# A recurrent four-layer model on eight cores: query normalisation folded into the output norm, with TensorE's ones summing half of the query squares

## The chip, the cores and the metric

One program runs on the 8 cores of one Trainium2 chip. The metric is the device time of the slowest core, in microseconds (us). Four batch rows are shared out to eight cores, so that two cores hold one row of 512 tokens with 256 features; each core's work has the same shape.

## The reference, cut to what matters

The model has four layers, each a token mixer and a feed-forward part with layer norms and residuals between them. The change touches the first three.

First layer: a state-space scan and two of eight experts. Its step size is a softplus:

```python
dt = softplus(dt_x @ W_dt.T + b_dt)
h = exp(dt * A) * h + dt * B_t * x_t          # 16 states for each of 256 features
y_t = (h * C_t).sum(states)
```

Second layer: a gated delta rule with 8 query and key heads and 16 value heads of 128, and an MLP with packed 4-bit weights:

```python
q, k = l2_norm(silu(conv(x Wq))), l2_norm(silu(conv(x Wk)))   # t / sqrt(sum(t*t) + 1e-6)
S = S * a_t;  u = (v_t - k_t S) * b_t;  S = S + k_t u;  o_t = (q_t / sqrt(128)) S
o = rms_norm(o) * rms_w                                        # o * rsqrt(mean(o*o) + 1e-6)
y = (silu(x Wg) * o) @ Wo
```

The output o_t is linear in q_t and is then divided by its own root mean square: a factor on q_t cancels there but for the 1e-6. With |q| standing for the sum of squares of a raw query plus 1e-6, rms_norm(o) of a normalised query equals the raw output over sqrt(mean(o*o) + 1e-6 * 128 * |q|).

Third layer: linear attention with 16 heads and two of sixteen experts. Fourth layer: latent attention and two experts.

## The kernel before, in words

Each engine has its own instruction stream; semaphores tie them. TensorE (PE) multiplies and turns tiles, ScalarE (ACT) evaluates functions and evicts, VectorE (DVE) does elementwise work, GpSimd (POOL) does masks, products and unpacking, SyncE (SP) issues the loads.

**Layer starts.** `norm_rows` (L110) makes normalised rows on VectorE, `turn_rows` (L135, matmuls at L141) turns them on TensorE into feature-major tiles, and `keep_turned` (L145) evicts them on ScalarE.

**First layer**, `mamba_and_experts` (L262). TensorE multiplies the input projection (L318), the step-size projection and the router scores, then the first expert's gate (L360). For each of two feature tiles, ScalarE's `small` makes exp(-|z|), VectorE's `small` makes its 1 + e and a four-term series of the logarithm (`log1p_small`, L71), ScalarE takes the logarithm, and VectorE's `join` (`log1p_join`, L78: five operations over 128x512, three of which choose between series and logarithm) and a few more give the step size. `hidden(0)` is the first expert's product. Then 32 turns: POOL and VectorE form B products (L515), VectorE scans (L617), TensorE sums over states (L334). SP issues code loads first, then the small weights, and one semaphore stands for all of them.

**Second layer**, `delta_rule_and_mlp` (L671). Gate rows (L843) and decay sums (rows of sums, ending at L1561) come once. Then four groups `gi` of four value heads and two query and two key heads; tokens go in CH = 4 chunks of 128. A group's parts:

- Projections by TensorE (L865, gate L876), causal convolutions on VectorE (`conv`, L1590, three taps after a first one on ScalarE), silu on ScalarE (L1226). Tiles 0 and 1 are keys, 2 and 3 queries, 4 to 7 values.
- Key squares are summed on VectorE (L1799) and folded into rates: `key_sums` (L1806 to L1809, once a group, the group's time mark) and `value_rates` (L1814, 16 columns).
- Queries: ScalarE squares them (L1231), TensorE multiplies ones by them (`squares`, L960), ScalarE takes logarithm and exponential (L1359, L1362), VectorE multiplies (`norm`, L1820).
- Grams (L892), decay factors (ScalarE, L1264 to L1270), `build_l` (L1604, L1608) and `build_a` (L1617 to L1625, whose last operation clamps the decay G from below), POOL's masks (L1450, L1456), TensorE's turn (L908) and POOL's copies into a compact tile (L1479).
- Two solves, `inverse(0)` for chunks 0 and 1 and `inverse(1)` for chunks 2 and 3. Each has levels s = 0 to 6: TensorE L934, L920, L924; VectorE masks the product (L1634 at level 0, L1639 above) and subtracts (L1653). The order of the work around the levels is written out by hand: the functions `middle_first(s)`, `beside_first(s)`, `beside_second(s)` of each engine say what it does between two steps of level s. In the first solve these are grams, convolutions and unpacking; in the second the state chain (read of the state by keys, L1035, by queries; value tokens, L1703) and the MLP (L972, L988).
- The tail: for each chunk VectorE takes the output times the gate, ScalarE squares it, TensorE multiplies ones by the squares (`out_norm`, L1075), ScalarE makes rsqrt, VectorE multiplies (L1748), TensorE projects (L1085). The next group's first convolutions lie in it.
- MLP units: 4-bit codes come by DMA, are split on VectorE (`take_unit`, L205 and L206), looked up on ScalarE (L215 to L217) and finished on POOL (L226 to L236).

**Third layer**, `linear_attention_and_experts` (L1908), starts with the same turning, then the mixer's input products (L2020).

Of the kernel before, what the change touches and what calls it, by code (L numbers as in the profile page):

```python
# [12 lines left out]
ALU = mybir.AluOpType  # L13
# [3 lines left out]
P = 128  # L17
BATCH, CORES = 4, 8
B, S, D = 1, 512, 256
CH = S // P  # L20
# [114 lines left out]
def turn_rows(pe, g):  # L135

    sig = g["ln_sig"]
    for t in range(NT):
# [3 lines left out]
    last.then_inc(sig["turned"], 1)  # L142

# [118 lines left out]
def mamba_and_experts(nc, g, d, E, M, weights, packed):  # L262
# [7 lines left out]
    with ExitStack() as ctx:  # L270
        sb = lambda n, s, t=F32: ctx.enter_context(nc.sbuf_tensor("ma_" + n, s, t))
        eb = lambda n, s, t=F32: ctx.enter_context(nc.sbuf_tensor("e0_" + n, s, t))
        sig = signals(nc, ctx, "ma", "load xp_ps xp dt_ps az ez w lz rz dt u b_bc c_bc da dbx h hc y_used yd turned rows0 rest1 rows1 rest2 rows2 b_row na "
# [7 lines left out]
        yd, wz, lz = sb("yd", [P, K2, S]), sb("wz", [P, K2, S]), sb("lz", [P, K2, S])  # L281

# [12 lines left out]
        pairs = [late[0], (wx[:], d["ma_wx"]), (wdt[:], d["ma_wdt"]), (bdt[:], d["ma_bdt"]), (na[:], d["ma_alog"]), (dp[:], d["ma_d"])]  # L295
# [4 lines left out]
        with nc.Block() as block:  # L300
            @block.sync
            def _(sp):
                load_codes(sp, packed, d, 0)
# [9 lines left out]
            def _(pe):  # L313
                turn_rows(pe, g)
                pe.wait_ge(sig["load"], 16 * len(pairs))
# [3 lines left out]
                last.then_inc(sig["xp_ps"], 1)  # L319
                pe.wait_ge(sig["xp"], 1)  # L320
                for k in range(K2):
                    pe.matmul(y_ps[k][:], wdt[:, k, :], xp[0:R, :], start=True, stop=True).then_inc(sig["dt_ps"], 1)
                for t in range(CH):
                    for k in range(K2):
                        last = pe.matmul(ps[DOWN][:, t * E:(t + 1) * E], xn_fm[:, k, t * P:(t + 1) * P], router[:, k, :], start=(k == 0), stop=(k == K2 - 1))
                last.then_inc(ex["lg"], 1)
# [98 lines left out]
            def _(act):  # L425
                norm_deviation(act, g, norm, g["ln_sig"])
                act.preload_act_table_set("natural_log_exp_and_others")
                act.wait_ge(sig["load"], 16 * len(pairs))
# [3 lines left out]
                keep_turned(act, g)  # L432
                for unit in range(EARLY_UNITS):
                    halve_unit(act, packed, unit)
# [3 lines left out]
                act.activation(rows[BC, :], xp[BC, :], ACT.Copy).then_inc(sig["rows0"], 1)  # L438

                def small(k):  # L440
# [4 lines left out]
                    act.activation(az[:, k, :], az[:, k, :], ACT.Exp, scale=-1.0).then_inc(sig["ez"], 1)  # L445

# [20 lines left out]
                small(0)  # L467
                act.wait_ge(sig["rest1"], 1)
                act.activation(mid[BC, :], rest[BC, :], ACT.Copy).then_inc(sig["rows1"], 1)
                small(1)  # L470
# [5 lines left out]
                logarithm(0)  # L476
                act.wait_ge(sig["rest2"], 1)
                act.activation(rows[0:2 * NS, :], rest[BC, :], ACT.Copy).then_inc(sig["rows2"], 1)
                logarithm(1)
                row_of_b(0)  # L480
# [37 lines left out]
            def _(dve):  # L518
# [4 lines left out]
                dve.memset(rep[:], -1.0).then_inc(ex["set"], 1)  # L523
                norm_rows(dve, g, norm)
# [13 lines left out]
                def routing():  # L538

                    dve.wait_ge(ex["neg"], 1)  # L540
                    dve.wait_ge(ex["set"], 4)
# [17 lines left out]
                def small(k):  # L559

                    dve.wait_ge(sig["ez"], k + 1)
                    dve.tensor_scalar(wz[:, k, :], az[:, k, :], 1.0, None, ALU.add).then_inc(sig["w"], 1)
                    dve.wait_ge(sig["w"], k + 1)
                    log1p_small(dve, st, az[:, k, :], dt[:, k, :])
# [43 lines left out]
                join(0)  # L608
                hidden(0)
                join(1)  # L610
# [60 lines left out]
def delta_rule_and_mlp(nc, g, d, following, packed):  # L671
# [22 lines left out]
    with ExitStack() as ctx:  # L694
# [107 lines left out]
        with nc.Block() as block:  # L802
# [29 lines left out]

            @block.tensor
            def _(pe):
                turn_rows(pe, g)

                def gate_rows():

# [2029 lines left out]
```

## Time and profile before

| | us |
|---|---|
| median of 3 runs (lowest to highest) | 888.31 (887.66 to 889.12) |
| the profiled execution | 888.8 |
| its slowest core (6), span | 887.1 |
| all cores, spans | 882.0 to 887.1 |

The granted TensorE clock was 0.951 to 0.957 on the mean over a core's span. All rows below are of core 6, in us from the start of its span. In the timeline a row is the start, the length, engine, line, operation, tiles written and read, shape and count; in brackets stands how long the engine had been idle before it and what released it. Neighbouring instructions of one line are drawn together, and x4 says how many.

### The profile page before, as it was taken

The numbers are of one execution on the slowest core, as the hardware profiler recorded it, in microseconds if no ns is written. First come the engines' busy times: TensorE is split into PE (matmuls) and PEld (weight loads), VectorE is DVE, ScalarE is ACT, GpSimd is POOL, SyncE is SP. The second block draws the span as 40 slices with busy tenths as digits, with TensorE's granted clock in tenths as the row PEclk, the third lists the DMA queues.
The fourth block names the chain that finished last, engine by engine and source line by source line (L and its number), as shares of the span: only waits on it lengthen the run. The fifth ranks groups of instructions, "written<-read, shape, count | busy, mean of one in ns | idle before, by whom it ended". The sixth has DMA issues, their size and how long they took to land. (4 is left out here: it accounts for less than half of the span.)

```text
span 887.1 us, 12452 instructions; the slowest of 8 cores (882.0 to 887.1 us)
## 1 busy us (share of the span) xinstructions
PE 777.6 (88%) x4067; PEld 587.8 (66%) x4067; DVE 643.5 (73%) x1449; ACT 478.8 (54%) x964; POOL 283.1 (32%) x354
## 2 busy tenths in 40 slices
PE   3779976379899998999989999899698999899998
PEld 1334434256797767977669876698466887667777
DVE  5999987778777986779876698755535666568862
ACT  3766623866458664587645686533333343445551
POOL 0164420547757463555545545400110000000000
PEclk9989996789999999999999999999898999799999
DMA  6100004000100103001020030000199200300000
GB/s 164 61 1 0 1 0 126 25 0 25 72 25 1 48 1 97 25 1 48 1 96 24 1 105 1 0 2 1 29 378 296 110 1 1 107 1 0 1 2 12
DMA packets 17439, 41.99 MB, mean 47 GB/s; under 512 B 7392, under 2 KB 8960, under 8 KB 15328
## 3 DMA queue, kind: packets, MB, share of 16 engines
q1 hardware_dynamic: 15712, 30.86, 11.7%
q0 software_dynamic: 1664, 10.34, 3.3%
q8 instruction: 33, 0.54, 0.2%
q14 instruction: 30, 0.25, 0.1%
HBM read 36.67 MB, written 0.26 MB: 42 GB/s over the span
## 5 line engine op out<-in xcount | busy, mean ns | idle before, releaser
L1590 DVE SCALAR_TENSOR_TENSOR dr_qkv<-bank,dr_cw,dr_qkv 128x511 f32<-128x511 f32 (+2 forms) x96 | 71.2, 746 | 2.0
L1298 ACT ACTIVATE dr_X<-bank 128x256 f32<-128x256 f32 x96 | 35.9, 385 | 52.3 <-PE bank L920 52.1
L934 PEld LDWEIGHTS bank<-dr_W,dr_X 128*128 128x128 f32 x384 | 49.2, 191 | 22.0 <-DVE dr_W L1639 16.4
L865 PE MATMUL bank<-xn_fm,dr_wq 128*128 128x512 f32 x128 | 62.9, 616 | 0.0
L515 POOL TENSOR_TENSOR ma_dbx<-ma_u,ma_b_row 128x512 f32<-128x512 f32 x32 | 43.1, 1352 | 53.2 <-DVE ma_h L617 34.7
L934 PE MATMUL bank<-dr_W,dr_X 128*128 128x128 f32 x384 | 52.0, 278 | 7.9 <-DVE dr_W L1639 7.9
L1479 POOL COPY dr_Lc<-dr_L 128x256 f32<-128x256 f32 x96 | 53.6, 608 | 0.0
L1985 PE MATMUL bank<-e_part,e_w 128*128 128x512 f32 (+1 forms) x200 | 52.7, 407 | 0.4 <-DVE shared L2178 0.4
L334 PE MATMUL bank<-ma_hc,ident 128*128 128x512 f32 x64 | 36.3, 653 | 12.0 <-DVE ma_hc L582 12.0
L617 DVE TENSOR_TENSOR_SCAN ma_h<-ma_da,ma_dbx 128x512 f32<-128x512 f32 x32 | 45.6, 1424 | 1.5 <-POOL ma_dbx L515 0.4
L1653 DVE TENSOR_TENSOR dr_Yb<-dr_Ya,bank 128x256 f32<-128x256 f32 x48 | 20.3, 422 | 32.2 <-PE bank L934 31.7
L1985 PEld LDWEIGHTS bank<-e_part,e_w 128*128 128x128 f32 (+1 forms) x200 | 36.8, 192 | 8.9 <-DVE shared L2178 1.3
L2073 ACT ACTIVATE e_hp<-shared 128x512 fp32r<-128x512 f32 (+1 forms) x25 | 15.8, 633 | 47.6 <-DVE shared L2178 47.6
L1639 DVE TENSOR_TENSOR dr_W<-bank,dr_same 128x256 f32<-128x256 f32 x96 | 37.4, 417 | 4.2 <-PE bank L924 3.1
L2432 POOL MEMSET mla_wv<- 128x512 f32 x1 | 0.5, 526 | 112.0 <-POOLq L49 112.0
L865 PEld LDWEIGHTS bank<-xn_fm,dr_wq 128*128 128x128 f32 x128 | 23.5, 199 | 17.5 <-issue 17.1
L2175 DVE TENSOR_TENSOR shared<-shared,bank 128x512 f32<-128x512 f32 (+1 forms) x25 | 17.2, 688 | 24.4 <-PE bank L1985 23.2
L972 PE MATMUL bank<-xn_fm,nv_wgt 128*128 128x256 f32 x128 | 34.3, 393 | 0.0
L972 PE MATMUL bank<-xn_fm,nv_wup 128*128 128x256 f32 x128 | 34.2, 391 | 0.0
L1450 POOL TENSOR_SCALAR_AFFINE_SELECT dr_L<-dr_L 128x512 f32<-128x512 f32 x16 | 10.6, 663 | 73.7 <-DVE dr_L L1608 73.7
L2011 PE MATMUL bank<-e_w,e_hp 128*128 128x256 f32 (+1 forms) x200 | 32.0, 304 | 1.0 <-DVE e_hp L2127 1.0
L1085 PE MATMUL bank<-dr_wo,dr_o 128*128 128x256 f32 x128 | 30.7, 383 | 2.3 <-DVE dr_o L1748 1.2
(404 smaller groups left out, 2218.1 us busy)
## 6 DMA issues: line engine op xcount, KB each, us to landing
e_w<-in_e_w POOLq DMA_DIRECT2D x4, 1328.0 KB, 18.8
dr_wq<-in_dr_wq SPq DMA_DIRECT2D x4, 1024.0 KB, 5.7
e_w<-in_e_w POOLq DMA_DIRECT2D x1, 2560.0 KB, 27.1
e_w<-in_e_w SPq DMA_DIRECT2D x1, 2048.0 KB, 13.8
dr_wg<-in_dr_wg SPq DMA_DIRECT2D x4, 512.0 KB, 6.6
dr_wo<-in_dr_wo SPq DMA_DIRECT2D x4, 512.0 KB, 4.3
mla_wo<-in_mla_wo SPq DMA_DIRECT2D x1, 2048.0 KB, 11.6
mla_wqn<-in_mla_wqn SPq DMA_DIRECT2D x1, 1536.0 KB, 7.2
```

The costliest lines, as they stand in the source:

```text
L334: pe.matmul(y_ps[k][:], ident[:], hc[:, i % 4, :], start=(n == 0), stop=(n == NS - 1)).then_inc(sig["y_used"], 1)
L515: pool.tensor_tensor(dbx[:, i % 4, :], u[:, k, :], b_row[:, n % 3, :], ALU.mult).then_inc(sig["dbx"], 1)
L617: dve.tensor_tensor_scan(h[:, i % 2, :], da[:, i % DA, :], dbx[:, i % 4, :], 0.0, ALU.mult, ALU.add).then_inc(sig["h"], 1)
L865: last = pe.matmul(ps[TILE[i]][:], wq[:, k, i * P:(i + 1) * P], xn_fm[:, k, :], start=(k == 0), stop=(k == K2 - 1))
L934: last = pe.matmul(ps[WB[j]][:, HW + q * P:HW + (q + 1) * P], X[:, j, q, :], W[:, j, of_pair(q)], start=True, stop=True)
L972: last = pe.matmul(ps[MLP][:, n * HS:(n + 1) * HS], w_[:, gi % 2, k, f * P:(f + 1) * P], xn_fm[:, k, z_ * HS:(z_ + 1) * HS], start=(k == 0 ...
L1298: act.activation(X[:, j].rearrange("p q n -> p (q n)"), ps[XB[j]][:, 0:HW], ACT.Copy).then_inc(sig["xt"], 1)
L1479: pool.tensor_copy(Lc[:, j, s - 1, :].rearrange("p (h n b) -> p h n b", h=HG, n=1 << s), L[:, c].rearrange("p h (b two n) -> p h two n b", ...
L1590: ins = dve.scalar_tensor_tensor(out=qkv[:, i, n:], in0=ps[TILE[i]][:, 0:S - n], scalar=cw[:, i, 3 - n:4 - n], in1=qkv[:, i, n:], op0=ALU. ...
L1639: dve.tensor_tensor(blocks(W[:, j]), blocks(ps[WB[j]][:, 0:HW]), bc(same[s - 1][:], 2, 1 << s), ALU.mult).then_inc(sig["w"], 1)
L1985: last = pe.matmul(ps[2 * (u % 2) + n][0:rows(u), :], l, r, start=(i == 0), stop=(i == len(terms) - 1))
L2011: last = pe.matmul(half_bank(4, t), part_, w2[0:rows(u), u, :], start=(u == 0 and t % 2 == 0 and n == 0), stop=(u == NU - 1 and n == 1), s ...
```

## The change: what it does

1. **Spare matmuls.** `stay_busy` multiplies ones by the identity into an unused bank, 128 columns each. `turn_rows` gets 11 ahead and 5 behind in the first layer, 14 and 5 in the second and third; group 0 gets 26 ahead of its first solve.
2. **First layer's head.** The input projection's weights are loaded first, with a semaphore of their own; the codes of unit 0 are issued by ScalarE. ScalarE evicts the turned rows before it waits for the loads, unpacks less ahead of the projections, and makes 1 + e (`sums`), the second tile's first series term (`series_begin`) and a mask (`choice`, positive where e is over 1/64). VectorE's join takes one predicated copy in place of three operations; `hidden(0)` comes after both joins. The router scores are split: tiles 0 and 1 ahead of the step-size matmuls, 2 and 3 behind.
3. **Queries aren't normalised.** Squares, ones-matmuls, logarithms, exponentials and products of that step are gone; grams and decayed queries use the raw ones. In the second solve ScalarE squares both query tiles in place, scaled so that they enter as 1e-6 * 128 * 128 * q * q, once the decayed queries and grams are done. They are added to the output's squares under the ones: for chunks 0 and 1 by VectorE (`with_query`), for chunks 2 and 3 by TensorE, with two more matmuls of 256 columns each into the same bank. The bias of the logarithm becomes 128e-12.
4. **Moved work in the second layer.** The clamps of G (`floors`) go from `build_a` to level 3 of the first solve; `value_rates` from level 6's middle to level 1's side; the state's zeros from VectorE to POOL; the key's read of the state waits for three value chunks, not four. The next group's `conv(0)` goes behind `gate(3)`.
5. **Group 0's head.** Silus of both query tiles follow those of the keys before the token turning, so one change of ScalarE's table is left of the later ones; decay exponentials follow it; all four convolutions run before the rows of sums; grams run before the decay rows. POOL finishes one unit at first, one after the second mask, two after the decayed queries, while ScalarE unpacks the last two at levels 3 and 5 and VectorE splits them at 2 and 4.

The diff, cut to its core (each @@ line names the engine's stream):

```diff
-def turn_rows(pe, g):
+def turn_rows(pe, g, ahead=0, behind=0):
...
+def stay_busy(pe, g, n, bank=7):
+    for i in range(n):
+        pe.matmul(g["ps"][bank][:, 0:P], g["ones"][:], g["ident"][:], start=True, stop=True)
...
@@ first layer: TensorE @@
-                turn_rows(pe, g)
-                pe.wait_ge(sig["load"], 16 * len(pairs))
+                turn_rows(pe, g, 11, 5)
+                pe.wait_ge(sig["wx_in"], 16)
...
@@ first layer: ScalarE @@
+                def sums(k):
+                    act.wait_ge(sig["ez"], k + 1)
+                    act.activation(wz[:, k, :], az[:, k, :], ACT.Copy, bias=1.0).then_inc(sig["w"], 1)
+                def series_begin(k):
+                    act.activation(dt[:, k, :], az[:, k, :], ACT.Copy, scale=-0.25, bias=1.0 / 3.0).then_inc(sig["tail"], 1)
+                def choice(k):
+                    if k == 0:
+                        act.wait_ge(ex["set"], 5)
+                    act.activation(mask[:, k, :], az[:, k, :], ACT.Relu, bias=least[:, 0:1]).then_inc(sig["mask"], 1)
...
@@ first layer: VectorE's join @@
-                    log1p_join(dve, st, az[:, k, :], wz[:, k, :], lz[:, k, :], dt[:, k, :])
+                    e, w_, ln_w, series = (t[:, k, :] for t in (az, wz, lz, dt))
+                    st.link(dve.scalar_tensor_tensor(out=w_, in0=w_, scalar=1.0, in1=e, op0=ALU.subtract, op1=ALU.subtract))
+                    st.link(dve.tensor_tensor(w_, ln_w, w_, ALU.subtract))
+                    dve.wait_ge(sig["mask"], k + 1)
+                    st.link(dve.copy_predicated(series, mask[:, k, :].bitcast(mybir.dt.int32), w_))
...
                 join(0)
+                join(1)
                 hidden(0)
-                join(1)
...
@@ second layer: TensorE @@
-                    def squares(i):
-                        pe.wait_ge(sig["sq"], at("sq", i - KG + 1))
-                        pe.matmul(ps[TILE[i]][:], ones[:], sq[:, i % 2, :], start=True, stop=True).then_inc(sig["ss"], 1)
...
                         if c == 0:
-                            pe.wait_ge(sig["vt"], at("vt", CH))
+                            pe.wait_ge(sig["vt"], at("vt", CH - 1))
...
                     def out_norm(c):
-                        pe.wait_ge(sig["osq"], at("osq", c + 1))
-                        pe.matmul(ps[OSS[c]][:], ones[:], osq[:, c % 2, :], start=True, stop=True).then_inc(sig["oss"], 1)
+                        if c < CH // 2:
+                            pe.wait_ge(sig["osum"], at("osum", c + 1))
+                            pe.matmul(ps[OSS[c]][:], ones[:], osq[:, c % 2, :], start=True, stop=True).then_inc(sig["oss"], 1)
+                        else:
+                            pe.wait_ge(sig["qq"], at("qq", 1))
+                            four = ps[OSS[c]][:].rearrange("p (k two n) -> p k two n", k=KG, two=2)
+                            for k in range(KG):
+                                pe.matmul(four[:, k], ones[:], bc(qkv[:, KG + k, c * P:(c + 1) * P], 1, 2), start=(k == 0), stop=False,
+                                          skip_group_check=True)
+                            pe.wait_ge(sig["osq"], at("osq", c + 1))
+                            pe.matmul(ps[OSS[c]][:], ones[:], osq[:, c % 2, :], start=False, stop=True, skip_group_check=True
+                                      ).then_inc(sig["oss"], 1)
...
-                    gram(0, False).then_inc(sig["kk_ps"], 1)
-                    squares(2)
...
-                    squares(3)
...
+                    else:
                         pe.wait_ge(pre["crow"], 1)
                         decay_rows(0, 0)
                         decay_rows(0, 1)
+                        stay_busy(pe, g, 26, 2)
...
@@ second layer: ScalarE @@
+                    def query_squares():
+                        act.wait_ge(sig["qg"], at("qg", CH))
+                        act.wait_ge(sig["kk_ps"], at("kk_ps", CH))
+                        both = qkv[:, KG:QK, :].rearrange("p k n -> p (k n)")
+                        act.activation(both, both, ACT.Square, scale=P * EPS ** 0.5).then_inc(sig["qq"], 1)
...
-                    st.link(act.activation(p, p, ACT.Ln, scale=1.0 / P, bias=eps[:, 0:1]))
+                    st.link(act.activation(p, p, ACT.Ln, scale=1.0 / P, bias=oeps[:, 0:1]))
...
@@ second layer: VectorE @@
-                    dve.memset(state[:], 0.0).then_inc(sig["s"], 1)
...
+                    def floors(c):
                         dve.tensor_scalar(flat(G[:, c]), flat(G[:, c]), LEAST, None, ALU.max).then_inc(sig["g"], 1)
...
                         elif s == 1:
                             build_l(2)
+                            value_rates()
...
                             build_a(3)
+                            floors(3)
...
                     def middle_first(s):
-                        if s == 6:
-                            value_rates()
+                        if s == 3:
+                            for c in range(CH - 1):
+                                floors(c)
+                        elif s == 6:
...
+                    def with_query(c):
+                        dve.wait_ge(sig["osq"], at("osq", c + 1))
+                        dve.wait_ge(sig["qq"], at("qq", 1))
+                        four = osq[:, c % 2, :].rearrange("p (k two n) -> p k two n", k=KG, two=2)
+                        dve.tensor_tensor(four, four, bc(qkv[:, KG:QK, c * P:(c + 1) * P], 2, 2), ALU.add).then_inc(sig["osum"], 1)
...
-                    norm(2)
-                    norm(3)
```

## Rows read from the trace of the kernel before

**Rows 1.** The page, core 6: busy table; the group of L1590 (us, mean ns)
```profile
PE 777.6 (88%) x4067; PEld 587.8 (66%) x4067; DVE 643.5 (73%) x1449; ACT 478.8 (54%) x964; POOL 283.1 (32%) x354
...
L1590 DVE SCALAR_TENSOR_TENSOR dr_qkv<-bank,dr_cw,dr_qkv 128x511 f32<-128x511 f32 (+2 forms) x96 | 71.2, 746 | 2.0
```

**Rows 2.** Windows: busy us of each engine, then TensorE's granted clock, DMA share, GB/s
```profile
core 6: us, PE busy (x) PEld busy (x) DVE busy (x) ACT busy (x) POOL busy (x), PEclk, DMA share, GB/s
148.00:152.00 4.00, 4.00 (x8) 1.93 (x8) 2.67 (x12) 0.91 (x4) 0.00 (x0) 0.50 0.80 281
336.00:340.00 4.00, 3.92 (x15) 3.41 (x16) 2.72 (x6) 1.91 (x2) 0.00 (x0) 0.57 0.97 372
451.00:459.00 8.00, 7.61 (x46) 6.86 (x46) 5.93 (x14) 3.58 (x7) 0.37 (x1) 0.79 0.53 206
```

**Rows 3.** Timeline, first layer: start us, us, engine, line, op, out<-in, [idle before <-releaser]
```profile
28.12 3.75 PE L360 MATMUL bank<-xn_fm,e_w 128*128 128x512 f32 x4 [1.76 <-DMA e_w<-in_e_w]
...
34.12 0.69 DVE L82 TENSOR_TENSOR ma_wz<-ma_wz,ma_dt 128x512 f32<-128x512 f32 x1
...
46.33 2.21 DVE L617 TENSOR_TENSOR_SCAN ma_h<-ma_da,ma_dbx 128x512 f32<-128x512 f32 x1 [0.40 <-POOL ma_dbx L515]
```

**Rows 4.** Timeline, second layer's start: rows made, gate rows multiplied
```profile
140.84 1.38 DVE L126 TENSOR_SCALAR s_mix<-x_res,ln_mv,ln_rstd 128x256 f32<-128x256 f32 x4
...
144.83 3.60 PE L843 MATMUL bank<-nv_acc,xn_fm 128*128 128x32 f32 x16 [1.55 <-ACT xn_fm L150]
```

**Rows 5.** Timeline, group 0's start, up to the second level of the first solve
```profile
160.85 0.28 DVE L1561 CAST dr_crow<-nv_hid 32x256 bf16<-32x256 f32 x1
...
170.63 2.73 DVE L1608 TENSOR_SCALAR dr_L<-dr_L,dr_br 128x128 f32<-128x128 f32 x4
...
174.88 2.07 PE L960 MATMUL bank<-dr_sq,ones 128*128 128x512 f32 x2 [8.57 <-ACT dr_sq L1231]
...
178.70 0.88 DVE L1608 TENSOR_SCALAR dr_L<-dr_L,dr_br 128x128 f32<-128x128 f32 x4
...
182.14 0.75 DVE L1634 TENSOR_TENSOR dr_W<-bank,dr_lmask 128x256 f32<-128x256 f32 x2
...
189.51 1.16 PE L934 MATMUL bank<-dr_W,dr_X 128*128 128x128 f32 x8 [1.85 <-DVE dr_W L1639]
```

**Rows 6.** Timeline, group 0 later: level 2 of the first solve, level 1 of the second
```profile
195.79 1.33 PE L934 MATMUL bank<-dr_W,dr_X 128*128 128x128 f32 x8 [2.30 <-DVE dr_W L1639]
...
226.48 0.71 PE L924 MATMUL bank<-dr_Ya,dr_Lc 128*128 128x128 f32 x4 [1.76 <-POOL dr_Lc L1479]
```

**Rows 7.** Timeline, group 0's end and group 1's start
```profile
294.09 1.02 PE L960 MATMUL bank<-dr_sq,ones 128*128 128x512 f32 x2
...
305.96 0.63 DVE L1625 TENSOR_SCALAR dr_G<-dr_G 128x512 f32<-128x512 f32 x1
...
306.97 1.16 PE L934 MATMUL bank<-dr_W,dr_X 128*128 128x128 f32 x8 [0.99 <-DVE dr_W L1639]
```

**Rows 8.** Timeline, group 1, level 6 of the first solve
```profile
327.69 6.19 POOL L1479 COPY dr_Lc<-dr_L 128x256 f32<-128x256 f32 x12
...
331.41 2.50 DVE L1814 TENSOR_TENSOR dr_be_all<-dr_be_all,dr_kr 128x16 f32<-128x16 f32 x1
...
332.59 1.05 PE L934 MATMUL bank<-dr_W,dr_X 128*128 128x128 f32 x8
...
336.08 1.47 PE L908 MATMUL bank<-ident,dr_L 128*128 128x128 f32 x8 [2.44 <-DVE dr_Y L1653]
```

**Rows 9.** Timeline, group 1, second solve
```profile
347.79 1.10 PE L1035 MATMUL bank<-dr_state,dr_qkv 128*128 128x256 f32 x4 [1.54 <-DVE dr_vtok L1703]
```

**Rows 10.** Timeline, third layer's start
```profile
640.50 1.98 PE L141 MATMUL bank<-ident,s_mix 128*128 128x128 f32 x8 [6.46 <-DVE s_mix L126]
...
643.75 5.38 PE L2020 MATMUL bank<-xn_fm,shared 128*128 128x512 f32 x8 [1.27 <-ACT xn_fm L150]
```

**Rows 11.** The source line L1806, all four groups: ns min/median/max, first and last start
```profile
L1806 DVE TENSOR_SCALAR dr_kr<-dr_kss x4: 171/172/172, 167.7 to 525.1; 128x8 f32<-128x8 f32 x4
```

More of the change, by code:

```diff
@@ L142, in turn_rows @@
     last.then_inc(sig["turned"], 1)
+    stay_busy(pe, g, behind)
 def keep_turned(act, g):
@@ L272, in mamba_and_experts @@
         eb = lambda n, s, t=F32: ctx.enter_context(nc.sbuf_tensor("e0_" + n, s, t))
-        sig = signals(nc, ctx, "ma", "load xp_ps xp dt_ps az ez w lz rz dt u b_bc c_bc da dbx h hc y_used yd turned rows0 rest1 rows1 rest2 rows2 b_row na "
+        sig = signals(nc, ctx, "ma", "load wx_in tail mask xp_ps xp dt_ps az ez w lz rz dt u b_bc c_bc da dbx h hc y_used yd turned rows0 rest1 rows1 rest2 rows2 b_row na "
                                      "order up_silu up_sg")
@@ L319, in _, with scores @@
                 last.then_inc(sig["xp_ps"], 1)
+                def scores(tiles):
+                    for t in tiles:
+                        for k in range(K2):
+                            last = pe.matmul(ps[DOWN][:, t * E:(t + 1) * E], xn_fm[:, k, t * P:(t + 1) * P], router[:, k, :],
+                                             start=(k == 0), stop=(k == K2 - 1))
+                    return last
+                pe.wait_ge(sig["load"], 16 * len(pairs))
+                scores((0, 1))
                 pe.wait_ge(sig["xp"], 1)
@@ L322, in _ @@
                     pe.matmul(y_ps[k][:], wdt[:, k, :], xp[0:R, :], start=True, stop=True).then_inc(sig["dt_ps"], 1)
[L323 to L326, printed above, removed]
+                scores((2, 3)).then_inc(ex["lg"], 1)
                 def reduce(i):
@@ L431, in _ @@
                 act.mul(na[:], na[:], -1.0).then_inc(sig["na"], 1)
-                keep_turned(act, g)
-                for unit in range(EARLY_UNITS):
-                    halve_unit(act, packed, unit)
+                halve_unit(act, packed, 0)
                 act.wait_ge(sig["xp_ps"], 1)
@@ L523, in _ @@
                 dve.memset(rep[:], -1.0).then_inc(ex["set"], 1)
+                dve.memset(least[:], -1.0 / 64.0).then_inc(ex["set"], 1)
                 norm_rows(dve, g, norm)
@@ L1129, in _ @@
                     k_tok(1)
-                    if gi == 0:
+                    if gi:
+                        mlp_down(gi - 1, 1)
+                    gram(0, False).then_inc(sig["kk_ps"], 1)
+                    pe.wait_ge(sig["kt"], at("kt", 1))
+                    gram(1, False).then_inc(sig["kk_ps"], 1)
+                    if gi:
+                        mlp_down(gi - 1, 2)
+                    else:
                         pe.wait_ge(pre["crow"], 1)
@@ L1440, in _ @@
             def _(pool):
-                pool.wait_ge(pre["crow"], 1)
-                for u in range(EARLY_UNITS, NEXT):
-                    finish_unit(pool, packed, 0, u)
+                pool.wait_ge(pre["cum"], 1)
+                finish_unit(pool, packed, 0, EARLY_UNITS)
                 for gi in range(NG):
@@ L1485, in _ @@
                     first_columns(0)
+                    if gi:
+                        pool.wait_ge(sig["qs"], at("qs", 0))
+                        pool.wait_ge(sig["s"], at("s", 0))
+                    pool.memset(state[:], 0.0).then_inc(sig["s"], 1)
                     upper(0)
                     upper(1)
+                    if gi == 0:
+                        finish_unit(pool, packed, 0, EARLY_UNITS + 1)
                     lower(2)
@@ L1493, in _ @@
                     decayed_queries((2, 3))
+                    first_columns(1)
                     if gi == 0:
@@ L1505, in _ @@
                 norm_rows(dve, g, row_norm)
-                dve.memset(qb[:], float(-0.5 * np.log(128.0)))
+                dve.memset(oeps[:], P * EPS * EPS)
                 for s in range(1, LV):
@@ L1859, in _ @@
                     gate(3)
+                    if more:
+                        dve.wait_ge(sig["cw_in"], 16 * (gi + 2))
+                        conv(0, then)
                     if more:
```

130 lines of the change are left out of this document (61 added, 69 removed).

## The prediction, made before the kernel ran

> **What bounds the kernel now.** The page's first part [rows 1] has TensorE busy 88% of the slowest core's span, and the chain of waits ends in it: what counts is what TensorE does and the places where it stands. The clock that it was granted comes next: at the second layer's start and in two dips inside delta-rule groups it is near the lower of its two levels (1.2 of 2.4 GHz), 0.50, 0.57 and 0.79 [rows 2]. Then the timeline, wait by wait. In the first layer TensorE waits for expert weights, and VectorE is the long engine to the second scan [rows 3]; the second layer starts cold [rows 4]; group 0 of the delta rule stands 8.57 us until ScalarE has made query squares [rows 5], with short stalls later [rows 6]; a steady group pays one square pass and one clamp in its head [rows 7], a stalled VectorE operation at level 6 [rows 8] and a wait for value tokens [rows 9]. A group takes (525.1 - 167.7) / 3 = 119.1 us on the average [rows 11]. The fourth layer isn't touched.
>
> The sum is made against the profiled execution, 888.8 us, which is 0.5 above the median of the runs.
>
> **The first layer: -4.3.** VectorE loses two full operations for each of two tiles in the join (the predicated copy), and the expert product moves behind the second join: five operations of 0.69 [rows 3] = 3.45. The first state products may be made before the scan, whose wait is 0.40 for the first and as much for its partner: -0.8 more. So the scan at 46.33 starts near 42.1. Bounds: one tile's share and the moved product, -2; and all eight operations out or over on ScalarE (8 x 0.69 = 5.5) with the 1.76 of idle before the expert matmuls gone, -7. I take the lower half since the eight need ScalarE to be free. The weights come through queues that the same bytes fill in another order: 0.
>
> **The second layer's start: -1.5.** Its gate rows run 3.60 at a clock of 0.50 [rows 2, 4]; warm, half, -1.8. Of the 14 matmuls ahead of the turning (0.47 each cold: 3.75 for four instructions, two to a matmul, is 1.88 for 512 columns) some reach past the first made tile: +0.3. Bounds -1.8 to +1.5 (all cold, all in the way).
>
> **Group 0's head: -8.1.** The squares and their 8.57 of idle go, and with them ScalarE's second and third table changes and the norm products on VectorE. What is late next is my reconstruction. The decay row is ready at 161.1 now [rows 5]; four convolutions of 0.75 [rows 1] now stand before it: 164.1, less the 1.5 that the layer starts earlier, 162.6; decay rows and grams take it to about 163.7. Then the 26 matmuls: cold 12.2, warm 6.1; two thirds cold 10.2, so 173.9, and the turned tile and first W follow near 174.3 instead of 182.14. That is -7.8, of which 1.5 is counted already: -6.3. All warm -10.1, all cold -4.2. The stall before the second level, 1.85 [rows 5], goes with clamps and a unit moved: -1.8, between 0 and -1.85.
>
> **Group 0 later: -4.9.** Level 2 idles 2.30 [rows 6]; of it the moved unit gives 1.5, the rest stays, for POOL still finishes a unit where VectorE scales L (2.73 against 0.88 undisturbed [rows 5]). Warmer from the start -0.7; level 6 without its small product -0.7; the wait for POOL's copy, 1.76 [rows 6], -1.7 (POOL has two units' work less ahead of it); value tokens -1.0; clamps at level 3 +0.4; two adds of query squares in VectorE's second solve +0.35.
>
> **Groups 1 to 3: -10.3.** The product of 16 columns at L1814 takes 2.50 and ends with POOL's copies, 327.69 + 6.19 = 333.88 against 331.41 + 2.50 = 333.91 [rows 8]. TensorE is free at 332.59 + 1.05 = 333.64 and goes on at 336.08, 2.44 late. Moved to level 1, where POOL has one mask operation at most, it costs 0.3. So -2.3 x 3; the clock dips behind it (4 us at 0.57: 1.7; 8 us at 0.79: 1.7 [rows 2]) -1.7 x 2; the key read no longer waits for the last value chunk (1.54 idle [rows 9]; one of the two remaining token products' time, about 0.6, is left to wait) -1.0 x 3. At the boundary two square passes of 1.02 leave the head [rows 7], 1.7 as neighbours overlap, and the same 1.7 comes back in the tail: **the titled edit**, four extra matmuls of 256 columns in the ones, is one for one in columns, but TensorE has no idle in the tail that hides it. The clamps (0.63 each) leave VectorE's head and its 0.99 of wait [rows 7]: net -0.25 x 3, and -0.26 x 3 at level 3's own start. Against it +0.3 x 3 for the moved product, +0.4 x 3 for the clamps at level 3, +0.35 x 2 for the adds, +1.7 for the last group's tail, which has no next head. -6.9 - 3.4 - 3.0 - 0.75 - 0.8 + 0.9 + 1.2 + 0.7 + 1.7 = -10.3. The bounds of the uncertain ones: the adds and clamps hidden altogether (-3), or at their full price, three clamps of 0.63 and two adds of 0.69 on the path, 3.3 a group (+7). ScalarE's one square over 1024 columns (below 2) lies in its 46% of idle; POOL's memset of the state in its 68%.
>
> **The third layer: +0.5.** TensorE's turning waits 6.46 for made rows [rows 10]; 14 cold matmuls are 6.6 and can start only with the layer's own program, near the wait's end, so they reach past it: +2.2; the router and gate matmuls, 5.38 cold, save 1.7 in warm clock. Bounds -1.7 to +2.5.
>
> **Sum:** -4.3 - 1.5 - 8.1 - 4.9 - 10.3 + 0.5 = -28.6; 888.8 - 28.6 = 860.2, less 0.5 to the median, less rounding: 860.
>
> **Rivals.**
> 1. *The stall at L1814 isn't its own*: VectorE's next two-input operation takes the wait over. Against it, the 96 convolution operations, many of them beside such copies, average 0.75 [rows 1]. It gives back 6.9 + 3.4 + 0.7 = 11.0: 871. Chance 0.10.
> 2. *The warm-ups don't warm* (the change doesn't do what it says): the clock rises only when real work comes, and the spare matmuls stand in the way. Second layer 3.0 worse (+1.5 for -1.5), group 0's head 4.2 for 6.3 and a further 2, third layer 2 worse, the rest of group 0 0.7 and some: +9.5, 869.5. For it: 0.50 for 4 us in which TensorE was busy throughout [rows 2]. Against: the matmuls are real 128-column products on the same engine. Chance 0.12.
> 3. *Slower: VectorE's new places wait for POOL.* L1814 took 2.50 where it would take some 0.43, 2.07 lost. The change puts 24 VectorE operations (four clamps, two adds, four groups) in other places; if each meets a copy run, 24 x 2.07 = 50, less 28.6: 909. It decides from 28.6 / 2.07, 14 of 24, on. Against: the clamp at 305.96 keeps 0.63 [rows 7], and a run of copies is 6.19 long among 119 us. Chance 0.03. The Trainium skill, SBUF — State Buffer, "Who interferes with whom", states the mechanism: VectorE and GpSimd share a pair of ports as an exclusive lock. By that rule the trace agrees in L1814's 2.50, which ends with POOL's run; it also says that a moved operation pays wherever POOL is at work.
> 4. *More is saved in the first layer and the head*: the first layer's -7 and the head's -10.1 come together with hidden adds, -28.6 - 2.7 - 3.8 - 1 = -36: 852. Chance 0.12.
> 5. The main case, 860, has the remaining 0.63; its own range, from the bounds above that are independent, is 853 to 867.
>
> **How the numbers follow.** A measurement of this kernel can tell 0.2%, 1.8 us, from no change. All cases but the third lie below 886.5, and of the third a part (few places meet a copy) is near nothing: faster 0.95, same 0.02, slower 0.03. The range leaves out the slower rival and the far half of either side: 850 to 871.
>
> **What would show it.** First W of group 0 near 170 (174.3 less the first layer's 4.3), no L960 rows and no idle of 8; the start of the second scan near 42; clock above 0.9 in the stretch of the gate rows and after level 6; the moved product below 1; the groups' average, from L1806 to L1806, near 112 where it was 119.1; the tail's ones matmuls at 256 columns without idle ahead of them. A clamp or add of 2 us or more speaks for the third rival; a gate-row stretch at 0.5 or a turning that starts later than its rows are made for the second; a long VectorE operation still ending with POOL's copies, under another line, for the first. Wrong altogether would be a wait on query squares in the tail, where TensorE has nothing else.

## The result, and the profile after

The changed kernel takes 863.25 us (median of 4 runs, 860.23 to 866.47) beside 887.98 of the kernel before: a ratio of 0.9722, 95% interval 0.9683 to 0.9762. 860 had been forecast, within 850 to 871. In some executions the cores of a die are granted a lower clock and the whole takes longer; every median and ratio here leaves those out. The profiled execution took 864.4; its slowest core is core 4.

```profile
span 862.6 us, 12791 instructions; the slowest of 8 cores (855.2 to 862.6 us)
PE 784.7 (91%) x4243; PEld 603.8 (70%) x4243; DVE 627.9 (73%) x1439; ACT 469.9 (54%) x947; POOL 281.5 (33%) x358
```

The busy part of the page, after. TensorE is busier in a shorter span [rows 1], in part with the spare matmuls. To see where the time went, each core's timeline was cut at the same events in both kernels: the second scan, the first made rows of each layer, and the first masked W of each solve. The table gives the median over the eight cores of each stretch, in us; all other kernels below were cut alike. "Solve 1" runs from the first W of a group's first solve to that of its second, "solve 2 and tail" from there to the next group's first W (in group 3 to the third layer's made rows).

| stretch | before | after | difference |
|---|---|---|---|
| start to second scan | 45.50 | 41.62 | -3.9 |
| to the second layer's made rows | 92.83 | 92.28 | -0.6 |
| to group 0's first W | 41.29 | 32.13 | -9.2 |
| group 0: solve 1 / solve 2 and tail | 38.59 / 79.31 | 38.58 / 77.83 | 0.0 / -1.5 |
| group 1 | 36.38 / 78.05 | 34.02 / 75.92 | -2.4 / -2.1 |
| group 2 | 36.38 / 78.97 | 34.02 / 75.92 | -2.4 / -3.0 |
| group 3 | 36.40 / 72.52 | 34.02 / 73.30 | -2.4 / +0.8 |
| third layer | 121.28 | 122.52 | +1.2 |
| fourth layer | 125.78 | 125.23 | -0.5 |
| whole span of the core | 884.47 | 857.37 | -27.1 |

Medians of stretches need not add up to that of the span. The median core gained 27.1, near the 28.6 of the sum; the slowest one only 24.5, since the cores now lie further apart.

The starts of the first and second layers, timeline of core 4 after:

```profile
27.56 3.75 PE L377 MATMUL bank<-xn_fm,e_w 128*128 128x512 f32 x4 [7.41 <-DMA e_w<-in_e_w]
...
42.79 2.20 DVE L666 TENSOR_TENSOR_SCAN ma_h<-ma_da,ma_dbx 128x512 f32<-128x512 f32 x1 [0.41 <-ACT ma_da L531]
...
133.69 4.99 PE L139 MATMUL bank<-ident,ones 128*128 128x128 f32 x28 [2.96 <-PEq L49]
...
136.82 1.38 DVE L126 TENSOR_SCALAR s_mix<-x_res,ln_mv,ln_rstd 128x256 f32<-128x256 f32 x4
138.52 1.12 PE L149 MATMUL bank<-ident,s_mix 128*128 128x128 f32 x8
...
141.03 0.22 ACT L1253 ACTIVATE dr_na<-dr_na 128x16 f32<-128x16 f32 x1 [3.95 <-DMA nv_acc<-in_c_tri]
...
142.61 1.94 PE L895 MATMUL bank<-nv_acc,xn_fm 128*128 128x32 f32 x16 [1.85 <-ACT xn_fm L159]
```

```profile
core 4: us, PE busy (x) PEld busy (x) DVE busy (x) ACT busy (x) POOL busy (x), PEclk, DMA share, GB/s
142.61:144.55 1.94, 1.94 (x17) 1.94 (x18) 0.00 (x0) 0.94 (x2) 0.00 (x0) 1.00 1.02 337
```

The second scan starts at 42.79 instead of 46.33 [rows 3], though the expert matmuls start only half a microsecond earlier (27.56 for 28.12). The gate rows take 1.94 where they took 3.60 [rows 4]: the granted clock of that stretch, the last line, is 1.00 instead of 0.50 [rows 2]. But ScalarE waited 3.95 us for a load, until 141.03, before it evicted the rows, which TensorE had turned by 139.64; the gate rows waited for that eviction.

Group 0's head, level 2 of its first solve and the start of its second solve (timeline, core 4):

```profile
161.99 7.61 PE L139 MATMUL bank<-ident,ones 128*128 128x128 f32 x52
...
170.08 0.86 DVE L1689 TENSOR_TENSOR dr_W<-bank,dr_lmask 128x256 f32<-128x256 f32 x2 [1.91 <-PE bank L960]
...
177.69 2.94 DVE L1660 TENSOR_SCALAR dr_L<-dr_L,dr_br 128x128 f32<-128x128 f32 x4
...
177.87 1.27 POOL L238 TENSOR_TENSOR nv_wup<-nv_wup,shared 128x512 f32<-128x512 f32 x1
...
182.31 2.04 PE L986 MATMUL bank<-dr_W,dr_X 128*128 128x128 f32 x8 [3.05 <-DVE dr_W L1694]
...
202.29 1.98 PE L928 MATMUL bank<-xn_fm,dr_wg 128*128 128x512 f32 x4 [1.27 <-ACT dr_gt L1316]
...
209.41 1.27 POOL L240 TENSOR_TENSOR nv_wdn<-nv_wdn,shared 128x512 f32<-128x512 f32 x1
...
209.91 2.66 DVE L1702 TENSOR_TENSOR dr_Ya<-ident,dr_W 128x256 f32<-128x256 f32 x2
...
215.65 1.33 POOL L240 TENSOR_TENSOR nv_wdn<-nv_wdn,shared 128x512 f32<-128x512 f32 x1
215.77 1.49 DVE L215 TENSOR_SCALAR nv_sg<-nv_code 128x512 int32<-128x512 int32 x1
```

First W is at 170.08, where 170 was forecast (over the cores 164.5 to 170.1; before, 178.0 to 182.1); no squares stand ahead of it. But scaling L still takes 2.94 beside GpSimd, TensorE's wait in level 2 of the first solve is 3.05 instead of 2.30 [rows 6], the gate matmuls wait for ScalarE at 202.29, and VectorE's operations are stretched at the second solve's start, where GpSimd now finishes units.

Level 6 of group 1 (timeline, core 4):

```profile
314.77 6.17 POOL L1526 COPY dr_Lc<-dr_L 128x256 f32<-128x256 f32 x12
319.50 1.05 PE L986 MATMUL bank<-dr_W,dr_X 128*128 128x128 f32 x8
320.20 0.81 DVE L1708 TENSOR_TENSOR dr_Y<-dr_Yb,bank 128x256 f32<-128x256 f32 x2 [0.35 <-PE bank L986]
320.77 1.06 PE L960 MATMUL bank<-ident,dr_L 128*128 128x128 f32 x8 [0.21 <-DVE dr_Y L1708]
```

TensorE's ones in the tail of group 0, the query squares first, and then the head of group 1 (timeline, core 4):

```profile
269.00 1.03 PE L1130 MATMUL bank<-dr_qkv,ones 128*128 128x256 f32 x4
269.86 1.02 PE L1133 MATMUL bank<-dr_osq,ones 128*128 128x512 f32 x2
...
285.68 0.66 PE L960 MATMUL bank<-ident,dr_L 128*128 128x128 f32 x4 [0.96 <-POOL dr_L L1497]
...
288.54 0.43 DVE L1689 TENSOR_TENSOR dr_W<-bank,dr_lmask 128x256 f32<-128x256 f32 x1 [1.06 <-PE bank L960]
```

The same turn of L in the kernel before (timeline, core 6) has no wait ahead of it:

```profile
297.98 0.60 PE L908 MATMUL bank<-ident,dr_L 128*128 128x128 f32 x4
```

The third layer's start (timeline, core 4):

```profile
614.23 5.78 PE L139 MATMUL bank<-ident,ones 128*128 128x128 f32 x28 [4.96 <-PEq L49]
615.24 1.48 DVE L126 TENSOR_SCALAR s_mix<-x_res,ln_mv,ln_rstd 128x256 f32<-128x256 f32 x4
619.84 1.12 PE L149 MATMUL bank<-ident,s_mix 128*128 128x128 f32 x8
...
622.23 3.67 PE L2081 MATMUL bank<-xn_fm,shared 128*128 128x512 f32 x8
```

TensorE goes on 0.21 us after level 6 instead of 2.44 [rows 8], beside the same copies. The ones over query squares follow without a gap. In the head of groups 1 to 3, where the square passes of queries had stood, TensorE now waits 0.96 us for the masked L, on every core; it had no wait there before. So the square passes had in part filled time in which TensorE would have waited. In the third layer the turning starts 3.1 us after the rows are made (615.24 + 1.48 = 616.72), held by the spare matmuls (over the cores 3.8 to 5.0 us after the first made row, where it had been 0.47); L2081 then takes 3.67 where L2020 took 5.38 [rows 10]. The moved product, the clamps and the adds of core 4, by source line:

```profile
L1882 DVE TENSOR_TENSOR dr_be_all<-dr_be_all,dr_kr x4: 170/170/1252, 180.5 to 517.4; 128x16 f32<-128x16 f32 x4
L1680 DVE TENSOR_SCALAR dr_G<-dr_G x16: 417/420/422, 188.6 to 527.6; 128x512 f32<-128x512 f32 x16
L1808 DVE TENSOR_TENSOR dr_osq<-dr_osq,dr_qkv x8: 680/680/682, 233.3 to 580.4; 128x512 f32<-128x512 f32 x8
```

The columns are shortest, median and longest in ns. The product takes 170 ns instead of 2.50 us except once, in group 0. On all eight cores no clamp takes more than 422 ns and no add more than 683.

### The profile page after: what moved, and what is told of

Read it like the earlier page. It is cut to its first block and busy times, and to the rows that moved or that the text cites. A ratio compares the mean times of both kernels' runs of the same rounds, so it can differ in the third digit from the quotient of the medians.

```text
span 862.6 us, 12791 instructions; the slowest of 8 cores (855.2 to 862.6 us)
## 1 busy us (share of the span) xinstructions
PE 784.7 (91%) x4243; PEld 603.8 (70%) x4243; DVE 627.9 (73%) x1439; ACT 469.9 (54%) x947; POOL 281.5 (33%) x358
## 5 line engine op out<-in xcount | busy, mean ns | idle before, releaser
L1526 POOL COPY dr_Lc<-dr_L 128x256 f32<-128x256 f32 x96 | 51.7, 586 | 0.0
L139 PE MATMUL bank<-ident,ones 128*128 128x128 f32 x160 | 27.3, 347 | 14.6 <-PEq L49 14.6
L1708 DVE TENSOR_TENSOR dr_Yb<-dr_Ya,bank 128x256 f32<-128x256 f32 x48 | 19.8, 420 | 26.8 <-PE bank L986 26.3
L139 PEld LDWEIGHTS bank<-ident,ones 128*128 128x128 f32 x160 | 26.3, 260 | 15.2 <-issue 15.2
```

The costliest lines, as they stand in the source:

```text
L139: pe.matmul(g["ps"][bank][:, 0:P], g["ones"][:], g["ident"][:], start=True, stop=True)
L1526: pool.tensor_copy(Lc[:, j, s - 1, :].rearrange("p (h n b) -> p h n b", h=HG, n=1 << s), L[:, c].rearrange("p h (b two n) -> p h two n b", ...
```

## The experiments

Most of them are read by a second table: the time from one level's subtraction on VectorE (L1653 before, L1708 after; at level 0 it is L1647 and L1702) to the next one's, which hardly varies between cores. In groups 1 to 3, in us:

| step | before | after |
|---|---|---|
| solve 1, level 0 to 1 | 6.59 | 5.31 (16 of 24) or 5.8 to 6.2 |
| level 1 to 2 | 3.68 | 3.79 |
| level 3 to 4 | 5.66 | 5.38 |
| level 5 to 6 | 7.95 | 5.71 |
| level 6 to solve 2's level 1, both steps | 8.65, or 10.3 in 14 of 24 | 8.65 in 24 of 24 |
| solve 2, level 1 to 2 | 7.48 | 6.62 |
| level 3 to 4 (the add) | 5.74 | 5.96, in group 3 5.74 |
| level 6 to the next group's level 0 | 41.94 | 42.51 |

**VectorE adds the query squares of chunks 2 and 3: the titled edit undone.**

```diff
-                        if c < CH // 2:
-                            pe.wait_ge(sig["osum"], at("osum", c + 1))
...
                     gate(2)
+                    with_query(2)
...
                     gate(3)
+                    with_query(3)
```

> The changed kernel, but VectorE adds the query squares of chunks 2 and 3 too (two more adds of 128x512 a group) and TensorE takes one ones-matmul a chunk. Theory A (TensorE has no idle in the tail, VectorE has little): four 256-column matmuls leave TensorE, 1.7 us a group, and two adds of about 0.7 us come before the ones-matmul, where they delay it. The tail changes by -1.7 to +1.4 us a group; I expect within 1 us a group, 860 to 867 in all. Rival B (the titled edit is what shortens the tail): steady groups 2 us longer, 110.2 becomes 112, and 871 in all. Rival C (the edit costs): steady groups 1.5 shorter, 857.

Against the kernel before it measured 0.9668 (0.9583 to 0.9754), too wide to tell it from the changed one. The steps do tell: only two stretches differ. Level 6 to the next group is 43.08 instead of 42.51, and the last group's second half is 72.12 instead of 73.30. So TensorE taking these squares, rather than VectorE adding them, is worth 0.57 us at each of three group boundaries and costs 1.18 in the last group: about -0.5 in all. Theory A held. Against the kernel before, though, with its 41.94, both ways lengthen the boundary: by 0.57 with the titled edit and by 1.14 without.

**No spare matmuls.** `stay_busy` loops over nothing.

> The changed kernel without any spare matmul. Theory A (they raise the clock): the gate rows of the second layer, 1.94 us with them, take 3.6 again; the clock in the 20 us before the first solve is lower; group 0's first W comes at about the same time, for 26 matmuls no longer stand before it, but its first levels run slower; the whole is 2 to 5 us longer, 866 to 869. Rival B (they only stand in the way): the turning in the second layer starts 1.3 us earlier and in the third 2 to 3 us earlier, the clock is no lower in the first solve, and the whole is 3 to 5 us shorter, 858 to 861.

0.9702 (0.9642 to 0.9761). The gate rows take 3.6 again. First W comes at nearly the same distance (31.92 for 32.13), but group 0's first solve takes 41.40 for 38.58, and the granted clock from 150 to 170 us is 0.57 to 0.84 over the cores, for 0.74 to 0.91. The third layer takes 121.24 instead of 122.52. The whole core is 1.3 longer, less than the 2 to 5 expected. Both theories hold at their places: A by 2.8 in group 0, B in the third layer, by an amount that a run below puts lower than this difference.

**The 16-column product back at level 6, and the product alone moved in the kernel before.**

```diff
                             build_l(2)
-                            value_rates()
...
                         elif s == 6:
+                            value_rates()
```

> The changed kernel with the product of 16 columns back in the middle of level 6. Theory A (its stall beside GpSimd's copies was worth 2.3 us a group and the clock's dip behind it more): it takes 2.5 us again in groups 1 to 3, level 5 to 6 takes 7.9 instead of 5.7, the dip comes back after it in most groups, 4 us a steady group: 875. Rival B (another operation stalls there in its place in the changed kernel, so nothing was won by the move): no difference, 863.

> The kernel before with only the product of 16 columns moved from level 6 to the side of level 1. Theory A: -2.2 us in level 5 to 6 of groups 1 to 3 and the clock's dip gone in most of them (1.7 each): 3 x 2.2 + 2 or 3 x 1.7 = -10 to -12, 877. Rival B (the stall moves to the next operation of VectorE): within 2 us of 888. Rival C (the dip has another cause than the stall, such as the work of the group's middle): -6.6 only, 881.5.

The first measured 0.9771 (0.9719 to 0.9822), core medians 8.4 above the changed kernel; the second 0.9894 (0.9848 to 0.9941), 7.3 below the kernel before, where 10 to 12 had been expected. Timeline of the first, core 6, group 1:

```profile
313.90 6.15 POOL L1526 COPY dr_Lc<-dr_L 128x256 f32<-128x256 f32 x12
317.45 2.62 DVE L1882 TENSOR_TENSOR dr_be_all<-dr_be_all,dr_kr 128x16 f32<-128x16 f32 x1
...
322.25 1.06 PE L960 MATMUL bank<-ident,dr_L 128*128 128x128 f32 x8 [2.56 <-DVE dr_Y L1708]
```

The product ends at 320.07 and GpSimd's run at 320.05: it waits for the rest of the run. Level 5 to 6 is 8.07 there, and 5.72 in the second kernel. A core-group is one group on one core, 24 of them in groups 1 to 3. The clock's dip behind the product comes in 5 of 24 in the first kernel, where most had been expected, in none of the second, in 14 before and in none after. So in these kernels the dip came only behind the idle time at level 6, which does not by itself bring it; what else decides, no run told. The second kernel lost 2.5 of its gain in group 0, where the second solve's first step went from 8.66 to between 9.6 and 11.3: TensorE waited 2.62 there for GpSimd's copy, instead of 1.76 [rows 6].

**The first layer alone in the kernel before.**

> The kernel before with the whole edit of the first layer and nothing else. Theory A (the second scan starts when VectorE has made both step sizes, and everything behind it moves with it): the second scan starts at 41.6 instead of 45.5 on the median core and the whole is 4 us shorter, 884. Rival B (what is won before the scans is given back in them, because GpSimd and TensorE bound the 32 turns): the scan is early but the second layer starts less than 2 us earlier.

0.9922 (0.9900 to 0.9944). Second scan at 41.39 for 45.50, the stretch behind it 92.04 for 92.83, everything further nearly as before: -5.0 on the median core. Theory A.

**Group 0's units where they were.**

```diff
-                        if gi == 0 and s in (3, 5):
-                            unpack_unit(act, packed, 0, NEXT + s // 2 - 1)
+                        if gi == 0 and 1 <= s <= NU - NEXT:
+                            unpack_unit(act, packed, 0, NEXT + s - 1)
```

> The changed kernel with ScalarE's and VectorE's work on group 0's last two MLP units back at levels 0 to 2 of the first solve; GpSimd's order stays. Theory A (group 0 gained nothing behind its head, because the units at levels 3 to 5 hold up ScalarE's gate evictions, so level 5 to 6 takes 7.25, and because GpSimd finishes them beside VectorE's operations of the second solve's start, 8.5): level 5 to 6 falls to 5.7, levels 0 to 2 become longer by up to 2, and the second solve's first step stays at 8.5, for GpSimd finishes the units where it did; group 0 changes by -1.5 to +1. Rival B (the unpacking has nothing to do with level 6): 7.25 stays.

0.9719 (0.9692 to 0.9746). Level 5 to 6 fell to 5.71, as A said, but level 0 to 1 rose from 5.2 to between 6.6 and 7.4 and level 1 to 2 from some 6.8 to between 8.0 and 9.5; the second solve's first step is 8.2 to 8.4. Group 0 is 1.3 longer: the new place is the better of two that both cost.

**The key read waits for four value chunks.** One line, `CH - 1` back to `CH`.

> The changed kernel, but the key's first read of the state waits for all four value chunks again. Theory A (the wait is worth what the step between levels 1 and 2 of the second solve lost, 7.48 to 6.62): that step takes 7.5 again in all four groups, +3.5 in all. Rival B (the step became shorter because the query read comes later or because VectorE is freer there): it stays at 6.6.

0.9753 (0.9721 to 0.9786). The step from level 1 to 2 of the second solve, 6.62 with the edit, is 7.48 in groups 1 to 3 on every core, and in group 0 7.48 on three cores and 8.95 to 10.4 on five: 0.87 a steady group, and 0.87 or 2.3 to 3.7 in group 0. The median core is 4.9 longer: theory A, and larger than the 3.5 expected.

**No spare matmuls in the third layer.**

> The changed kernel without the spare matmuls of the third layer alone. Theory A (they start only when the layer's program starts, reach past the made rows and cost more than the clock gives back): the third layer takes 121.2 us instead of 122.5 on the median core, as before the change, and the whole is 1.2 us shorter. Rival B (the difference between the kernels' third layers is noise of loads): the same 122.5.

0.9680 (0.9659 to 0.9702). The third layer's median is 121.28. But with spare matmuls the medians of other kernels here were 121.3 to 122.5, and single cores spread from 120.6 to 123.1. Over all kernels here the means are 121.90 with them (64 cores) and 121.44 without (48): they cost about 0.45, less than single cores differ by, and most of the 1.2 of the profiled execution was its own.

**GpSimd's finishing of group 0's last two units cut to 8 columns.** Part of the MLP's weights is left unfinished.

```diff
-    pool.tensor_tensor(to, to, v["hi4"][:, r_, :], ALU.add).then_inc(nv["v1"], 1)
+    pool.tensor_tensor(to[:, few], to[:, few], v["hi4"][:, r_, few], ALU.add).then_inc(nv["v1"], 1)
```

> The changed kernel, but GpSimd's four products and sums on each of group 0's last two MLP units cover 8 columns of 512 (the rest of these weights is left unfinished, so part of the MLP isn't computed). Theory A (group 0 gained nothing behind its head because these passes lie beside the second solve's start, where VectorE's operations with two inputs wait for them): the first step of group 0's second solve falls from 8.5 to the 6.6 of the other groups, its VectorE product from 2.66 to 1.1, and the whole by about 2 us. Rival B (group 0's step is long for another cause, the table change of ScalarE or a load): 8.5 stays.

0.9661 (0.9645 to 0.9678). The first step of group 0's second solve is 6.60 on every core, for 8.5. The timeline of core 3:

```profile
205.54 0.20 POOL L239 TENSOR_TENSOR nv_wdn<-nv_wdn,shared 128x8 f32<-128x8 f32 x1
...
207.41 1.14 DVE L1703 TENSOR_TENSOR dr_Ya<-ident,dr_W 128x256 f32<-128x256 f32 x2
207.44 0.58 POOL L241 TENSOR_TENSOR nv_wdn<-nv_wdn,shared 128x8 f32<-128x8 f32 x1
```

The two products that took 2.66 take 1.14 when GpSimd's passes are short; GpSimd's pass beside them takes 0.58, and the same kind of pass ahead of them 0.20. Theory A: 1.9 us of group 0 are this contention.

**The clamps back at the chunks' blocks.**

```diff
-                            floors(3)
...
                         last.then_inc(sig["a0"], 1)
+                        dve.tensor_scalar(flat(G[:, c]), flat(G[:, c]), LEAST, None, ALU.max).then_inc(sig["g"], 1)
```

> The changed kernel with the four clamps of the decay tile back at the end of each chunk's block at levels 0, 2 and 3. Theory A (moved clamps shorten the step from level 0 to 1, on the path of VectorE, by 0.8 to 1.3 us and cost nothing at level 3): 5.3 to 5.8 becomes 6.6 in groups 1 to 3, level 3 to 4 goes from 5.38 to 5.66 or stays, the whole is 3 to 5 us longer. Rival B (the head's step became shorter because the squares left): 5.3 stays, no difference.

0.9753 (0.9736 to 0.9769). Level 0 to 1 is 6.64 for 5.31 or 5.82, level 3 to 4 is 5.66 for 5.38, level 2 to 3 4.85 for 4.96; a first solve takes 35.50 for 34.02. The whole core is 4.3 longer. The clamps' move is worth about 1.5 us a group: theory A.

**A version from these findings, and the changed kernel beside it.**

```diff
-                turn_rows(pe, g, 14, 5)
+                turn_rows(pe, g)
...
-                        if c < CH // 2:
+                        if c < CH // 2 or gi == NG - 1:
...
+                keep_turned(act, g)
                 act.wait_ge(pre["load"], 16 * len(pairs))
...
-                keep_turned(act, g)
```

> A version from the findings: the changed kernel without the third layer's spare matmuls, with ScalarE evicting the turned rows of the second layer before it waits for loads, and in the last group VectorE adding the query squares of chunks 2 and 3 (TensorE in the other groups). By the runs so far: the last group's tail -1.2, the third layer -0.4 to -1.3, the second layer's start -0.5 to -1.5 on cores where the loads are late: 2 to 4 us below the changed kernel of the same call. Rival (the gate rows wait for the same loads, and the tails don't add up): within 1 us.

> The changed kernel once more, unaltered, beside the candidate on the same chip: 860 to 866, steady group 110, last group's tail 73.3.

858.75 us (858.28 to 861.32), 0.9674 (0.9655 to 0.9692), and 861.21 (861.11 to 863.77) for the changed kernel, 0.9695 (0.9675 to 0.9714). The medians lie 2.5 apart and the intervals overlap, so the gain as a whole is likely, not shown. Its parts stand in the traces: the last group 72.12 for 73.30, and from made rows to gate rows 3.6 to 4.1 on all cores, where the changed kernel had 4.0 to 6.1.

## Why the prediction was right, and where a step missed

**The first layer, -4.3:** -3.9 to the scan and -0.6 behind it; alone in the kernel before, -5.0. The sum of VectorE's removed operations came near; no run tells them from the other edits of this layer. **The second layer's start and group 0's head, -7.8 to first W:** -9.2. The clock half of the start is right (1.94 for 3.60), but the gate rows begin 4.66 after the made rows on the mean of eight cores, 3.82 before, so about half of the -1.5 was left; the way to first W gave more than the -6.3. That this is the squares' doing is read from the trace, where the idle of 8.57 [rows 5] is gone; no run tells it from the new order of the head. Spare matmuls in the head cost it next to nothing (31.92 without, 32.13 with) and save 2.8 behind it. **Level 0 to 1 in group 0, -1.8:** 7.46 became 5.22, -2.2.

**Group 0 later, -4.9: this step failed.** The two halves of group 0 gave -1.5 together, of which -2.2 is the step just named; the rest lost 0.7. Three terms missed. In level 2 of the first solve 1.5 was to be saved; the steps from level 1 to 3 became 1.3 longer (6.28 and 5.19 before, 6.77 and 6.08 after), and L is still scaled beside GpSimd (2.94). Level 6 was to gain 0.7; level 5 to 6 became 0.9 longer (6.31, now 7.25). The copy that TensorE waits for in the second solve was to give 1.7; that step gave 0.2 (8.66, now 8.50). The key read's term was there (0.87, and more on some cores when undone). What had been left out is that the moved work on units 4 and 5 lands beside other things: "POOL has two units' work less ahead of it" was right, and that work came to lie beside the second solve's VectorE operations (1.9, by the short finish) and ScalarE's share ahead of gate evictions (level 5 to 6 is 7.25, 5.72 with the units elsewhere: 1.5). It is the third rival's mechanism at a place that the rival didn't name. The Trainium skill, SBUF — State Buffer, "Who interferes with whom", has VectorE and GpSimd exclude each other on a shared pair of ports; the runs agree, with 2.66 against 1.14 for one pair of products and one product of 2.62 that ends with GpSimd's run. Of the 24 operations that the rival did name, none waited.

**Groups 1 to 3, -10.3:** -11.5. By terms: the product -2.2 a group for -2.3, and +0.1 at its new place for +0.3; the dips gone, 14 of them on 8 cores, 1.75 a core of 1.7 each, where two had been forecast; the key read -0.87 for -1.0; the adds +0.22 in level 3 to 4 for +0.35; the last group's tail +1.65 (its half +0.78, with -0.87 in it) for +1.7. The first mis-sized term is the clamps: forecast near nothing (-0.25 and -0.26 for leaving, +0.4 for arriving), measured -1.5 a group, about 4 in all. Two of them, 0.63 each, were on VectorE's path in full ahead of level 1, and their new place has slack.

**The titled edit**, with the squares that it replaces, is the second mis-sized term. Four matmuls for two square passes were taken as one for one, nothing at a boundary. Measured, a boundary became 0.57 longer (42.51 for 41.94): the passes had in part filled a wait for the masked L, which now stands open at 0.96, and their price in the tail is paid in full. Whether the move of `conv(0)` has a share in the 0.57, no run tells. With first W as the cut, 1.13 more a group is lost in the head, between first W and its subtraction (0.68 before, 1.81 after), and 0.57 less ahead of it. So the edit is worth about -0.5 against VectorE adding the same squares, and it is no gain at a boundary against the kernel before.

**The key sums** come 112.6 to 113.6 apart on the average over the cores, where 112 was forecast. **The third layer, +0.5:** +0.45 on the means.

The first rival fell with the changed kernel and the one that moves the product alone: nothing else stalled in its place. The second fell at the second layer and group 0, where the clock rises; its cost side was right in the third layer. The fourth was right only in that the head gave more than forecast, 1.4 where it had 3.8. That the total came so near is in part luck: the miss in group 0 (5.6) and the boundaries were covered for the most part by the clamps (about 4) and the head (1.4). The rest shows in the result: the slowest core gained 2.6 less than the median one, and the gain was 24.7 where 28 had been forecast.

## What to carry to other kernels

Before GpSimd's elementwise passes are moved out of the way of one wait, look at what VectorE does where they land: a 16-column product waited for the rest of a run of copies, and a move that cleared one such place filled another. An operation that an engine does in series ahead of a chain's first step, as the two clamps here, is worth its full duration, however small its share of busy time. An operation that fills a wait is worth less than its duration when it leaves, and costs all of it where there is no wait: one for one in columns was not one for one in time. Spare matmuls pay where TensorE would otherwise wait on other engines, and cost where the wait ends before they do: compare their end with the time at which the real operand is ready.

## What the runs showed of the hardware that had not been expected

The clock's dips from level 6 to solve 2 were on or off by core and group: 14 of 24 before, 15 in the kernel with the first layer alone, 5 with the product moved back, none in the others. They came always behind 2.4 us or more of idle TensorE, never in groups without it, and cost 1.4 to 1.7 us each. And most steps of the delta rule in groups 1 to 3 repeat to 0.06 us or better over cores and executions, so that a change of 0.2 us in a step can be read from one profile where whole times need 1.8; level 0 to 1 is the exception, with values of 5.3, 5.8 and 6.2.
